# Band mask of local attention: added by VectorE in the maximum, in place of two TensorE products

### What does this kernel compute?

```python
qb = q.reshape(b, H, nb, w, dh)                  # w = 128, nb = 8, H = 12
kb = _band_blocks(k, w)                          # each block with its left and right neighbour
sb = jnp.einsum('bhnqd,bhnkd->bhnqk', qb, kb)
allowed = (jj - i >= 0) & (jj - i <= 2 * w)
bias = jnp.where(allowed & valid, kbb, -1000000000.0)
sb = sb + bias[:, None]
probs = jax.nn.softmax(jnp.concatenate([sg, sb_flat], axis=-1), axis=-1)
pb = probs[..., ng:]
out = jnp.einsum('bhnqk,bhnkd->bhnqd', pb, vb)   # and the global token's share
```

### Which lines change?

The natural scores are no longer masked on TensorE. VectorE's instruction adds a row of three mask blocks (low, zero, high) from SBUF to the scores in PSUM, negates the sum, writes it back to PSUM, and gives the minimum of it as the negated maximum. A constant tile of 128 x 384 values is loaded at the start. The transposed scores keep their mask products.

```diff
+        bandq = sb("bandq", [P, 3 * P], F32)
...
-                            nc.vector.tensor_reduce(nmx[:, vn % 3, h:h + 1], nat_bank(v)[:, 0:w], AX.X, ALU.max,
-                                                    negate=True).then_inc(max_done, 1)
+                            at = P if vn == 0 else 0
+                            nc.vector.tensor_tensor_reduce(
+                                nat_bank(v)[:, 0:w], nat_bank(v)[:, 0:w], bandq[:, at:at + w], -1.0, -BAND_OUT * 2.0,
+                                ALU.add, ALU.min, nmx[:, vn % 3, h:h + 1]).then_inc(max_done, 1)
...
-                            edges = [(i, m) for i, m in enumerate(win) if m != n]
                             mm(s_ps[:, 0:len(win) * P], q, stack[0:K_NAT, H + h, blk(win[0], len(win))], start=True,
-                               stop=False)
-                            for i, m in edges:
-                                ins = mm(s_ps[:, blk(i)], idb[:, :], bandb[:, 0 if m < n else 1, :], start=False,
-                                         stop=(i, m) == edges[-1])
-                            ins.then_inc(nat_mm, 1)
+                               stop=True).then_inc(nat_mm, 1)
...
+        "bandrow": _np.concatenate([low, 0.0 * low, high], axis=1)
```

More of the change, by code:

```diff
@@ L70, in window, with program @@
     return [m for m in (n - 1, n, n + 1) if 0 <= m < NB]
-def program(nc, x, xcol, pad, emb, wqkv, wo, w1, w2, lnr, lnl, lnf, wc, ident, band, cols, decay, convw, wout, bo2,
+def program(nc, x, xcol, pad, emb, wqkv, wo, w1, w2, lnr, lnl, lnf, wc, ident, band, bandrow, cols, decay, convw, wout, bo2,
             ln12, aw1, ab1, aw2, ab2, wg, bg, mw1, mb1, mw2, mb2, route, qrows, krows, out):
@@ L400, in program @@
         consts = [
-            (idf[:, :], ident), (bandf[:, :, :], band), (colc[:, :], cols), (embs[:, :], emb),
+            (idf[:, :], ident), (bandf[:, :, :], band), (colc[:, :], cols), (bandq[:, :], bandrow), (embs[:, :], emb),
             (lfa[:, :], lnf[0:DLO, :]), (lfb[0:DHI, :], lnf[DLO:D, :]),
@@ L1539 @@
         "wc": _np.concatenate([g[t + "Wc"].T, row(g[t + "bc"])]),
-        "ident": _np.eye(P, dtype=_np.float32), "band": _np.stack([low, high], axis=1), "cols": cols,
+        "ident": _np.eye(P, dtype=_np.float32), "band": _np.stack([low, high], axis=1), "bandrow": _np.concatenate([low, 0.0 * low, high], axis=1), "cols": cols,
         "decay": g[a + "decay_logit"].reshape(-1, 1), "convw": g[a + "conv_w"].reshape(DM, KC),
```

### What did one profiled run look like?

How to read it: one execution, slowest core, us unless ns; L and a number is a source line. 1 busy time by engine, 2 the same in 40 slices (tenths; PEclk the granted TensorE clock), 3 DMA queues, 4 the chain that set the end, 5 groups by cost and what they waited for, 6 DMA issues and landing times.

```text
span 1192.5 us, 24603 instructions
## 1 busy us (share of the span) xinstructions
PE 909.6 (76%) x8503; PEld 690.5 (58%) x8503; DVE 688.0 (58%) x2340; ACT 560.6 (47%) x1511; POOL 493.0 (41%) x707
## 2 busy tenths in 40 slices
PE   2887899778889994872688889967888994871476
PEld 0656756556766663650467766746776673751465
DVE  2788944368895445432689964367896535423132
ACT  1647873354788333110447883344788333120133
POOL 4027764401787443104007874300787524112133
PEclk9889988988898895775789998988999896685799
DMA  3200000020000001002200000020000001001563
GB/s 92 68 2 3 3 18 1 3 71 1 3 3 17 1 1 71 1 1 86 78 6 3 3 17 1 1 66 9 3 3 15 4 1 71 1 1 54 139 173 100
DMA packets 30282, 35.62 MB, mean 30 GB/s; under 512 B 10890, under 2 KB 22996, under 8 KB 29862
## 3 DMA queue, kind: packets, MB, share of 16 engines
q1 hardware_dynamic: 16922, 21.11, 6.1%
q10 hardware_dynamic: 10952, 8.06, 2.6%
q0 software_dynamic: 2272, 4.74, 1.2%
HBM read 28.97 MB, written 4.68 MB: 28 GB/s over the span
## 4 chain that ended last, share of the span: by engine, by line
PE 47%; DVE 22%; issue 9%; DMA 7%; ACT 5%; SPq 4%; POOL 4%; POOLq 2%; ACTq 0%; DVEq 0%
PE bank L1345 5%; PE bank L1203 4%; DMA stack<-mtr 4%; DVE nmx L940 4%; PE bank L1355 4%; PE bank L1356 3%; PE bank L1303 3%; SPq L461 3%; PE bank L1261 2%; PE bank L1378 2%; PE bank L1236 2%; PE bank L1220 2%; PE bank L1326 2%; PE bank L1443 2%; PE bank L1306 1%
## 5 line engine op out<-in xcount | busy, mean ns | idle before, releaser
L551 POOL TENSOR_TENSOR p<-p 128x384 f16<-128x384 f32 (+1 forms) x320 | 271.8, 863 | 311.6 <-ACT p L703 302.3
L702 ACT ACTIVATE p<-bank 128x384 f32<-128x384 f32 (+1 forms) x384 | 180.6, 470 | 92.9 <-PE bank L1306 77.5
L940 DVE TENSOR_REDUCE nmx<-bank 128x1 f32<-128x384 f32 (+1 forms) x384 | 191.0, 514 | 20.7 <-PE bank L1264 18.4
L703 ACT ACTIVATE p<-bank 128x384 f16<-128x384 f32 (+1 forms) x384 | 181.2, 472 | 0.0
L1303 PE MATMUL bank<-stack 103*128 103x128 bf16 x1056 | 150.3, 227 | 19.8 <-DMA stack<-mtr 14.3
L1261 PE MATMUL bank<-stack 100*128 100x384 bf16 (+1 forms) x384 | 129.3, 346 | 44.8 <-DVE nmx L940 43.0
L1306 PE MATMUL bank<-bandb,idb 128*128 128x128 bf16 x672 | 139.1, 227 | 0.0
L513 POOL TENSOR_TENSOR rstd<-ve,colc 128x1 f32<-128x1 f32 x96 | 54.2, 565 | 158.4 <-DVE ve L801 158.1
L1326 PE MATMUL bank<-vst,p 128*128 128x49 bf16 x2112 | 117.4, 187 | 0.8 <-POOL p L551 0.8
L1303 PEld LDWEIGHTS bank<-stack 103*128 103x128 bf16 x1056 | 89.7, 101 | 46.8 <-DMA stack<-mtr 20.9
L1264 PE MATMUL bank<-bandb,idb 128*128 128x128 bf16 x672 | 109.1, 236 | 0.0
(11 more groups left out here) (257 smaller groups left out, 1945.5 us busy)
## 6 DMA issues: line engine op xcount, KB each, us to landing
w1t<-in_mw ACTq DMA_DIRECT2D x23, 256.0 KB, 2.7
mw2s<-in_mw SPq DMA_DIRECT2D x2, 2048.0 KB, 8.0
xt<-xs SPq DMA_DIRECT2D x23, 129.0 KB, 2.2
w2s<-in_w SPq DMA_DIRECT2D x4, 576.0 KB
lnrow<-in_lnr SPq DMA_DIRECT2D x4, 480.0 KB
stack<-mtr SPq DMA_DIRECT2D x96, 3.0 KB
b2t<-in_mb ACTq DMA_DIRECT2D x23, 64.0 KB, 3.4
wqb<-in_wqkv SPq DMA_DIRECT2D x6, 218.2 KB
```

Source lines behind the costliest of these rows:

```text
L551: nc.gpsimd.tensor_tensor(p2[:, u % RING, 0:w], p32[:, u % RING, 0:w], p1[:, u % RING, 0:w], ALU.subtract).then_inc(p2_pool, 1)
L702: nc.scalar.activation(p32[:, s % RING, 0:w], ps[2 + s % 3][:, 0:w], ACT.Exp).then_inc(p32_ready, 1)
L703: nc.scalar.activation(p1[:, s % RING, 0:w], ps[2 + s % 3][:, 0:w], ACT.Exp).then_inc(p1_ready, 1)
L940: nc.vector.tensor_reduce(nmx[:, vn % 3, h:h + 1], nat_bank(v)[:, 0:w], AX.X, ALU.max, negate=True).then_inc(max_done, 1)
```

### What were the times without the change?

| What | Value |
|---|---|
| time, median of 3 runs | 1192.79 us (1190.12 to 1198.17) |
| the profiled execution: time, span | 1194.52 us, 1192.5 us |
| granted TensorE clock, mean | 0.854 |
| TensorE busy (weight loads apart) | 909.6 us, 76% |
| VectorE busy | 688.0 us, 58% |
| ScalarE busy | 560.6 us, 47% |
| GpSimd busy | 493.0 us, 41% |
| L940, the maximum | 384 instructions, 191.0 us, mean 514 ns |
| L1261, natural scores | 384 instructions, 129.3 us, mean 346 ns |
| L1264, mask products on them | 672 instructions, 109.1 us, mean 236 ns |

### What did the forecast say?

It took no engine alone as the attention loop's bound, but a chain of waits through VectorE's maxima and the score product. 1192.8 + 10 + 14 - 8 gave about 1209 us, 8 times in 10 between 1185 and 1245.

### Faster or slower?

Run time went up by 0.91%.

The kernel with the change takes 1203.38 us (median of 6 runs, 1201.54 to 1209.32), the kernel before beside it 1193.74 us. The ratio is 1.0091, with a 95% interval of 1.0059 to 1.0123: slower by about 0.9%. Timed a second time it came out at 1208.69 against 1195.74 us, ratio 1.0090 (1.0064 to 1.0117). The ratios are worked out from the single runs of both kernels and are not the quotients of the medians, which can differ from them within the interval (1.0108 in the second timing).

What follows compares the result with a forecast made beforehand.

Steps and rivals of the forecast that it cites:

- the three outcomes: Whole kernel's time against before: faster by over 1% (chance 0.17), within 1% (0.24), slower by over 1% (0.59).
- The shorter TensorE unit gives back 8 us: Attention loop: two band products fewer save 0.11 us per unit, counted for a quarter of 288 units; nothing ahead of it.
- Each maximum costs 0.10 us more, 10 us ahead of the loops and 14 us in them: VectorE's one-element result, written apart, adds 0.10 us: for all 4 x 24 units ahead, for half of 288 inside.
- the stream itself costs nothing extra: VectorE's maximum: writing the masked scores out adds no time over the reduction's 547 ns for 384 elements.
- 303 ns for 288 more elements: VectorE: reduction 547 ns for 384 elements, PSUM-and-SBUF addition 244 ns for 96; 288 more would cost the addition about 303 ns.
- No engine paces alone: Attention loop, 20 us stretch: VectorE busy 18.69 us, TensorE 17.13, ScalarE 16.77, GpSimd 15.81; none sets the pace alone.
- Faster, 1168 us, if the maximum costs what the reduction did: Strongest faster case: shorter TensorE unit counts in most of the loop, giving back some 25 us; faster by over 1%: 0.17.

### Why was the prediction right in its time and wrong in its parts?

The time, 1209 us forecast and 1203.4 measured, and the direction held. Of the three outcomes the one called most likely, slower by over 1% (0.59), did not come; slower by 0.91% is within 1% (0.24). The sum behind the time, minus 8 us for TensorE and plus 24 us for VectorE, was wrong in both terms, in opposite directions: by the two halves measured apart they are about plus 4.5 and plus 6 us. That the sum came out near is luck.

- **Main cause of the slowdown.** Both halves of the change cost time. Taking away the two mask products alone, with VectorE's old reduction kept, made the kernel 0.38% slower (0.12 to 0.65%); adding the mask on VectorE alone, with the products kept, 0.51% (0.23 to 0.78%). Together they make 0.89%, and the change measured 0.90% beside them. The cause of the first half is TensorE's granted clock, which fell from 0.858 to 0.825 when the products went. Of the second half, VectorE's longer run of maxima ahead of the loops accounts for 2 to 2.6 us; the rest of it is not placed.
- **The shorter TensorE unit gives back 8 us: this step failed, and the sum had no term for the granted clock.** On TensorE 0.11 us per unit are saved: from the score to the next product it is 0.17 us where it was 0.28. But the next natural score (the kind whose maximum is taken) needs a VectorE result, so part of the saving turns into waiting: with the products gone alone, TensorE's natural scores stood idle for maxima for 56.8 us, against 43.0 before. And the clock falls. In one stretch of the kernel with the change TensorE was busy 4.34 of 7 us where it had been busy 5.76, and in the stretches after that the mean granted clock was 0.83 and 0.62 where it had stayed at 1.00, so that the score took 0.50 us in place of 0.34. With the products gone alone, the first twelve units of each of the four attention loops took 45.7 us in all, at clocks of 0.50 to 0.57, against 40.5 us at 0.69 to 0.98 before; these 5.2 us are all of the loops' growth (405.0 to 410.3 us). That the clock sets this time shows in the kernel before alone, where such twelve units took 9.36 us at 0.98 and 10.89 at 0.69. Putting as many unneeded products behind the score's signal brought these units to 38.5 us, the mean clock of the runs back to 0.859 and the time to 1.0007 of before, 4.4 +- 3.1 us less than without them. So it is TensorE's lighter load, by way of the clock, that costs the time of this half. The products put back also delay what follows them on TensorE; a delay without the load was not tried.
- **Each maximum costs 0.10 us more, 10 us ahead of the loops and 14 us in them: the mechanism was right, the size too large.** The maximum is now two instructions, a stream of 561 ns for 384 elements (549 for the old reduction) and a read of the accumulator of 138 ns. The Trainium skill, "VectorE: DVE Perf Modes", section "Two Vector instructions with no wait between them", says that an operation that writes out its accumulator is two; the trace agrees, with 384 such reads. But the read overlaps the next instruction: maxima that follow one another start every 0.52 us instead of 0.49, so the term is 0.03 us and not 0.10, and the four stretches ahead of the loops grew by 2.0 us in all (53.4 to 55.4), not by 10. All of VectorE's half is worth about 6 us, not 24. That the stream itself costs nothing extra came out, but the reason given did not show it: 303 ns for 288 more elements was the difference between the rows of two operations, not a time per element of either.
- **No engine paces alone: it held.** In 20 us of the loop VectorE went from 18.69 to 17.97 us busy, TensorE from 17.13 to 15.87, GpSimd from 15.81 to 14.38. Over all four loops no engine was busy for more than 86% of the time before or 84% after.
- **Faster, 1168 us, if the maximum costs what the reduction did: this way was closed too.** With exactly the old reduction and no mask products, the kernel took 1202.4 us against 1195.7.

Open: only 2 to 2.6 of VectorE's 6 us are seen in a profile, ahead of the loops. With as many unneeded products put back, the kernel with the new maximum has loops of 406.9 us and the one with the old 400.3, which would hold the rest; with the mask products in place the loops do not differ that way (403.8 with the new maximum, 405.0 with the old). Open, too, is why the stage after the last loop lost some 4 us in both profiles of the change and in no other kernel, at a lower granted clock (0.65 in the stage of convolutions, 0.71 before). Neither half alone shows these 4 us, so part of the agreement between the halves' sum and the whole may be chance: each of these ratios is known to some 0.3%.

### What carries over to other kernels?

Work taken from an engine that waits for another one in every round can come back as waiting, as it did here; before counting it as a gain, look at what ends the idle time in front of its next instruction. Look at the granted clock too: here it fell from 0.858 to 0.825 when 672 products that looked dispensable were taken from TensorE, and the loops got longer (405.0 to 410.3 us). Judge a change of two halves by running each half alone: here both lost, and the sum of an expected gain and an expected loss landed near the measured time by chance.

### What did the runs show of the hardware that was not expected?

In the change, removing 672 of 8503 products lowered TensorE's busy time by only 1%, 909.6 to 901.8 us, at a mean clock of 0.821 in place of 0.854. With these products gone and the old maximum kept, putting as many back that nothing reads made the kernel 4.4 +- 3.1 us faster. The same twelve units at the start of a loop took 9.36 us at a granted clock of 0.98 and 10.89 us at 0.69 in one execution of the kernel before. A masked maximum that writes its stream back to PSUM took hardly longer than a plain reduction that writes one element (561 and 549 ns for 384 elements); what it adds is the accumulator's read, 138 ns, most of it hidden behind the next instruction.
